# An attention and feed-forward layer on one core: a reordered lead-in, and weight splits moved to the last two head pairs

### What is the reference?

```python
q, k, v = heads(x @ Wq.T), heads(x @ Wk.T), heads(x @ Wv.T)
scores = q @ k.T / sqrt(16)
diff = t[..., None, :] - splat_positions            # t is q or k; 8 splats for each head
gauss = exp(-0.5 * sum(diff * diff) / exp(log_scales) ** 2)
dirp = tanh(sum(diff * directions / (norm(directions) + 1e-8)))
splat = (amp * qg) @ kg.T + dir_strength * (amp * qg * qd) @ (kg * kd).T
guided = scores + position_sensitivity * splat
attn = (1 - blend) * softmax(mask(scores)) @ v + blend * softmax(mask(guided)) @ v
x = layernorm(x + attn @ Wo.T)
x = layernorm(x + keep_2_of_4(silu(x @ w_gate) * (x @ w_up)) @ w_down)
```

### Which lines change?

The features' products read the rounded halves of the projections (three products for one) in place of a float32 copy, which is gone; the square's product stays in float32. The score scale moves into the exponential and into the query feature's factor. Features are made for both queries and keys of the first 512 tokens, then of the second. The first pair's stacks are filled by token half: SyncE issues the projections' first half and the first head's features, GpSimd the projections' second half and the second head's features; the row maxima of the first half start when its loads are there. The low halves of features move from GpSimd to VectorE. The mask of a head's own columns becomes a constant (`own`). The values are made at the end of the lead-in. The tokens load in four parts. The eight weight splits move from every second step of pairs 5 and 6 to the first four steps of the second query group in pairs 6 and 7.

```diff
-    A_FIRST = ([("xt", 0), ("xt", 1), ("wt", 0), ("xt", 2), ("xt", 3), ("wt", 1)]
-               + [("proj", 0, w, hf) for w in range(2) for hf in range(2)] + [("bt", 0), ("bt", 1)]
-               + [(k, 0, w, hf) for w in range(2) for hf in range(2) for k in ("gauss", "dirp")])
+    A_FIRST = ([("xt", 0), ("xt", 1), ("wt", 0), ("wt", 1), ("xt", 2), ("xt", 3), ("proj", 0, 0, 0), ("proj", 0, 1, 0),
+                ("proj", 0, 0, 1), ("bt", 0), ("proj", 0, 1, 1)]
+               + [(k, 0, w, hf) for hf in range(2) for w in range(2) for k in ("gauss", "dirp")])
+    A_LATER = ([("proj", 1, w, hf) for w in range(2) for hf in range(2)] + [("wt", 2), ("wt", 3), ("bt", 1), ("v", 0)]
+               + [(k, 1, 0, hf) for hf in range(2) for k in ("gauss", "dirp")] + [("v", 1)]
+               + [(k, 1, 1, hf) for hf in range(2) for k in ("gauss", "dirp")] + [("v", 2), ("v", 3)])
...
+    early_rows = [it for it in row_items(0) if it[3] < TPG]
+    late_rows = [it for it in row_items(0) if it[3] >= TPG]
+    before = [use("proj", 1, 0, 0), use("proj", 1, 0, 1)]
+    for u in (("proj", 1, 1, 0), ("proj", 1, 1, 1), ("wt", 2), ("wt", 3), ("bt", 1), ("v", 0)):
+        before += early_rows[:2] + [use(*u)]
+        del early_rows[:2]
+    for f in range(TPG, len(features)):
+        before += late_rows[:3] + [use("gauss", *features[f]), use("dirp", *features[f])] + late_rows[3:6] + [("lo", f)]
...
+        def first_base(queue, done, w, hf):
+            queue.wait_ge(reused[0], 3)
+            queue.wait_ge(a_act, A_ACT[a_index[("proj", 0, w, hf)] + 1])
+            queue.wait_ge(a_dve, A_DVE[a_index[("proj", 0, w, hf)] + 1])
+            for hh in range(2):
+                stack(queue, 0, hh, ("bq", "bk")[w], done[hf][hh], slice(hf * BANK, hf * BANK + BANK))
+        def first_features(queue, done, hh):
+            for f in range(4):
+                _, w, hf = features[f]
+                queue.wait_ge(feat_h, f + 1)
+                queue.wait_ge(feat_l, f + 1)
+                stack(queue, 0, hh, ("fq", "fk")[w], done[hf][hh], slice(hf * BANK, hf * BANK + BANK))
...
-            sp.wait_ge(reused[0], 3)
-            for w, base, feature in ((0, "bq", "fq"), (1, "bk", "fk")):
...
+            for w in range(2):
+                first_base(sp, st_sp, w, 0)
+            first_features(sp, st_sp, 0)
...
-            for n in range(8):
-                c, w, hf = n // 4, n // 2 % 2, n % 2
-                cols = slice(hf * BANK, hf * BANK + BANK)
-                pool.wait_ge(feat_h, n + 1)
-                pool.tensor_tensor(feat_lo[w][:, c, cols], gauss[c][w][:, cols], feat_hi[w][:, c, cols].bitcast(F32),
-                                   ALU.subtract).then_inc(feat_l, 1)
...
+            for w in range(2):
+                first_base(pool, st_pool, w, 1)
+            first_features(pool, st_pool, 1)
+            pool.wait_ge(a_pe, a_index[("dirp", 0, 1, 1)] + 1)
+            pool.wait_ge(feat_l, 4)
+            for b in range(1, NB):
+                constant_rows(b)
...
-                if s >= SPP * (PAIRS - 3) + 4 and s % 2 == 0 and work:
+                if steps[s][0] >= PAIRS - 2 and TPG <= s % SPP < 2 * TPG and work:
                     m, (n, src, hi, lo) = work.pop(0)
                     split(m, n, src, hi, lo)
...
-                               ACT.Exp).then_inc(exp_done, 1)
+                               ACT.Exp, scale=SCALE).then_inc(exp_done, 1)
...
-                    pe.matmul(ps[:, bank, :], bt[:, c, 0], lin[c][w][:, cols], start=True, stop=False)
-                    mm = pe.matmul(ps[:, bank, :], bt[:, c, 2], sq[c][w][:, cols], start=False, stop=True)
...
+                    mm = three(ps[:, bank, :], (bt_hi[:, c, j], bt_lo[:, c, j]),
+                               (base_hi[w][:, c, cols], base_lo[w][:, c, cols]), True, kind == "dirp")
+                    if kind == "gauss":
+                        mm = pe.matmul(ps[:, bank, :], bt_sq[:, c], sq[c][:, w, cols], start=False, stop=True)
...
+            def feature_low(f):
+                c, w, hf = features[f]
+                cols = slice(hf * BANK, hf * BANK + BANK)
+                dve.wait_ge(feat_h, f + 1)
+                dve.tensor_tensor(feat_lo[w][:, c, cols], gaussian(c, w, cols), feat_hi[w][:, c, cols].bitcast(F32),
+                                  ALU.subtract).then_inc(feat_l, 1)
...
-                    link(dve.tensor_scalar(dirp[c][w][:, cols], dirp[c][w][:, cols], spk[:, c, 11 if w == 0 else 9:][:, 0:1],
-                                           spk[:, c, 10:11], ALU.mult, ALU.add))
```

More of the change, by code:

```diff
@@ L84, in row_items @@
     def row_items(p):
-        return [("max", p, hh, i, c, v, nv) for hh in range(KC) for i in range(T)
+        groups = [range(TPG * g, TPG * (g + 1)) for g in range(G)] if p == 0 else [range(T)]
+        return [("max", p, hh, i, c, v, nv) for tiles in groups for hh in range(KC) for i in tiles
                 for c, piece in enumerate(row_pieces(i))
@@ L107, in build_kernel @@
-    A_USES = A_FIRST + A_LATER
[L108 to L117, removed]
@@ new lines, in build_kernel, with use @@
+    A_USES = A_FIRST + A_LATER
+    A_BANK = [n % 7 for n in range(len(A_FIRST))] + [NR + n % NR for n in range(len(A_LATER))]
+    A_READ = {"xt": "ad", "wt": "ad", "bt": "ad", "proj": "ad", "gauss": "a", "dirp": "a", "v": "a"}
+    features = [u[1:] for u in A_USES if u[0] == "dirp"]
+    a_index = {u: n for n, u in enumerate(A_USES)}
+    def use(*u):
+        return ("a", a_index[u])
+    early_rows = [it for it in row_items(0) if it[3] < TPG]
+    late_rows = [it for it in row_items(0) if it[3] >= TPG]
@@ L121, in build_kernel @@
+    before += (early_rows + late_rows + [("rows", 0), use("v", 2), ("turn_max", 0)] + nexts[:LEAD // 2] + [use("v", 3)]
+               + nexts[LEAD // 2:])
     at_step = [[] for _ in steps]
@@ L154, in build_kernel @@
     vector_items = before + [it for here in at_step for it in here] + after
-    ring = [it for it in vector_items if it[0] not in ("rows", "a")]
+    ring = [it for it in vector_items if it[0] not in ("rows", "a", "lo")]
     ring_at = {it: r for r, it in enumerate(ring)}
@@ L232, in build_kernel @@
         early = ExitStack()
[L233 to L240, removed]
+        sq = [sb("sq0", [P, 2, S], F32, early)]
+        gauss = [sb("gauss0", [P, 2, S], F32, early)]
+        dirp = [sb("dirp0", [P, 2, S], F32, early)]
+        sb("spare", [P, 2, S], F32, early)
         w_hi = sb("w_hi", [P, 3, KC, D], F32R, early)
@@ L271, in build_kernel @@
         wins = sb("wins", [P, 4, BANK], BF16)
-        x_loaded = [sem(f"x_loaded{n}") for n in range(2)]
+        x_loaded = [sem(f"x_loaded{n}") for n in range(4)]
         w_loaded, spl_loaded = [sem(f"w_loaded{n}") for n in range(4)], sem("spl_loaded")
@@ L284, in build_kernel @@
         st_loaded = [[sem(f"st_loaded{b}{hh}") for hh in range(2)] for b in range(NB)]
+        st_sp = [[sem(f"st_sp{hf}{hh}") for hh in range(2)] for hf in range(2)]
+        st_pool = [[sem(f"st_pool{hf}{hh}") for hh in range(2)] for hf in range(2)]
         m_loaded = sem("m_loaded")
@@ L321, in loads @@
         def loads(b, count):
-            return 16 * (12 * count + max(count - 1, 0))
+            return 16 * (13 * (count - 1) if b == 0 else 12 * count + (count - 1))
         A_ACT, A_DVE = counted(A_USES, A_READ, "a"), counted(A_USES, A_READ, "d")
         F_ACT, F_DVE = counted(F_USES, F_READ, "a"), counted(F_USES, F_READ, "d")
-        a_index = {u: n for n, u in enumerate(A_USES)}
         f_index = {u: n for n, u in enumerate(F_USES)}
@@ L342, in build_kernel, with stack @@
         block = ctx.enter_context(nc.Block())
+        def stack(queue, p, hh, part, done, cols=slice(0, S)):
+            b, h = p % NB, 2 * p + hh
+            c, r = h // HPC, HD * (h % HPC)
+            for dst, src, row in {"bq": ((q_st, base_hi[0], BASE), (q_st, base_hi[0], BASE + HD), (q_st, base_lo[0], BASE + 2 * HD)),
+                                  "bk": ((k_st, base_hi[1], BASE), (k_st, base_lo[1], BASE + HD), (k_st, base_hi[1], BASE + 2 * HD)),
+                                  "fq": ((q_st, feat_hi[0], FEAT), (q_st, feat_hi[0], FEAT + HD), (q_st, feat_lo[0], FEAT + 2 * HD)),
+                                  "fk": ((k_st, feat_hi[1], FEAT), (k_st, feat_lo[1], FEAT + HD), (k_st, feat_hi[1], FEAT + 2 * HD))}[part]:
+                queue.dma_start(dst[b][row:row + HD, hh, cols].bitcast(F32),
+                                src[r:r + HD, c, cols].bitcast(F32)).then_inc(done, 16)
+        def first_base(queue, done, w, hf):
[10 more added lines that the diff above has]
+                stack(queue, 0, hh, ("fq", "fk")[w], done[hf][hh], slice(hf * BANK, hf * BANK + BANK))
         @block.sync
@@ L347, in _, with tokens, weights @@
             xv = X[0].rearrange("(t p) d -> p t d", p=P)
[L348 to L362, removed]
+            def tokens(n):
+                sp.dma_start(x_sb[:, 2 * n:2 * n + 2, :], xv[:, 2 * n:2 * n + 2, :]).then_inc(x_loaded[n], 16)
```

(111 more changed lines are left out.)

171 lines of the change are left out of this document (56 added, 115 removed).

### Where does the old version spend its time?

How to read it: one execution, slowest core, us unless ns; L and a number is a source line. 1 busy time by engine, 2 the same in 40 slices (tenths; PEclk the granted TensorE clock), 3 DMA queues, 4 the chain that set the end, 5 groups by cost and what they waited for, 6 DMA issues and landing times.

```text
span 444.3 us, 6639 instructions
## 1 busy us (share of the span) xinstructions
PE 403.9 (91%) x2218; PEld 262.5 (59%) x2218; DVE 320.1 (72%) x909; ACT 234.6 (53%) x452; POOL 112.7 (25%) x146
## 2 busy tenths in 40 slices
PE   6782799779999999999999999779988989999995
PEld 6530775356556556556566566346534558888884
DVE  1944579985879988989979789646801436999956
ACT  2833245324656757666667577435766675544200
POOL 8207601311032032031230320966341020000000
PEclk9988699855999999999999999958998999999999
DMA  6014665100006225135044056400000000000002
GB/s 191 4 32 65 100 104 94 30 4 1 0 16 97 38 39 93 19 61 86 2 80 69 5 95 167 165 5 0 2 5 0 2 0 1 0 1 1 1 1 94
DMA packets 12106, 19.69 MB, mean 44 GB/s; under 512 B 5076, under 2 KB 8148, under 8 KB 12072
## 3 DMA queue, kind: packets, MB, share of 16 engines
q1 hardware_dynamic: 10296, 18.97, 21.6%
q0 software_dynamic: 768, 0.28, 0.3%
q10 hardware_dynamic: 1008, 0.02, 0.1%
HBM read 5.26 MB, written 1.05 MB: 14 GB/s over the span
## 4 chain that ended last, share of the span: by engine, by line
PE 71%; DVE 9%; DMA 5%; issue 4%; ACT 4%; SPq 3%; POOL 3%; ACTq 1%; DVEq 0%
PE ps L889 17%; PE ps L863 14%; PE ps L828 14%; PE ps L799 6%; PE ps L699 4%; PE ps L701 4%; PE ps L700 4%; SPq L361 3%; ACT pr L647 2%; DVE ps L1163 2%; PE ps L850 2%; DMA q_st<-m_t 2%; DMA sc<-L_attn_gsa_strength_dram 2%; PE ps L758 1%; DMA raw<-in_L_ffn_w_gate_dram 1%
## 5 line engine op out<-in xcount | busy, mean ns | idle before, releaser
L647 ACT ACTIVATE pr<-ps 128x512 f32<-128x512 f32 (+2 forms) x320 | 158.8, 561 | 105.6 <-PE ps L889 103.3
L1163 DVE CUSTOM_DVE_ANT_0 ps<-ps,causal 128x512 f32<-128x512 f32 (+3 forms) x256 | 146.0, 613 | 41.5 <-PE ps L828 39.5
L828 PE MATMUL ps<-k_st,q_st 115*128 115x512 f32 (+5 forms) x384 | 128.1, 391 | 14.7 <-issue 11.3
L889 PE MATMUL ps<-q_st,k_st 67*128 67x512 f32 (+7 forms) x384 | 133.6, 392 | 4.2 <-DMA q_st<-m_t 4.0
L889 PEld LDWEIGHTS ps<-q_st,k_st 67*128 67x128 f32 (+1 forms) x384 | 72.8, 203 | 76.5 <-ACT pr L647 39.5
L828 PEld LDWEIGHTS ps<-k_st,q_st 65*128 65x128 f32 (+1 forms) x384 | 74.1, 208 | 31.3 <-issue 14.8
L863 PE MATMUL ps<-pr,vx 128*32 128x512 f32 (+3 forms) x768 | 86.8, 526 | 3.0 <-POOL pr L491 2.0
L491 POOL TENSOR_SCALAR_AFFINE_SELECT pr<-pr 128x512 f32<-128x512 f32 x64 | 40.5, 634 | 117.1 <-ACT pr L647 117.0
L1156 DVE TENSOR_REDUCE mpart<-ps 128x2 f32<-128x256 f32 (+2 forms) x96 | 55.0, 597 | 8.9 <-PE ps L828 8.8
L1163 DVE DVE_READ_ACCUMULATOR2_ANT mpart<- 128x1 f32 x256 | 36.0, 141 | 0.0
L863 PEld LDWEIGHTS ps<-pr,vx 128*32 128x32 f32 x768 | 15.7, 110 | 26.6 <-ACT pr L647 17.6
(11 more groups left out here) (168 smaller groups left out, 500.1 us busy)
## 6 DMA issues: line engine op xcount, KB each, us to landing
q_st<-base_hiq SPq DMA_DIRECT2D x32, 64.0 KB
q_st<-feat_hiq SPq DMA_DIRECT2D x32, 64.0 KB
k_st<-base_hik SPq DMA_DIRECT2D x32, 64.0 KB
k_st<-feat_hik SPq DMA_DIRECT2D x32, 64.0 KB
x_sb<-_attn_hidden_states_dram SPq DMA_DIRECT2D x2, 512.0 KB, 5.2
q_st<-base_loq SPq DMA_DIRECT2D x16, 64.0 KB
q_st<-feat_loq SPq DMA_DIRECT2D x16, 64.0 KB
k_st<-base_lok SPq DMA_DIRECT2D x16, 64.0 KB
```

The costliest lines, as they stand in the source:

```text
L647: act.activation(pr[:, s % NP, 2 * hh + vs[0]:2 * hh + vs[-1] + 1, d:BANK], src, ACT.Exp).then_inc(exp_done, 1)
L828: mm = pe.matmul(ps[:, slot, at:at + n], q_st[b][0:rows, hh, i * P:(i + 1) * P], k_st[b][0:rows, hh, first:first + n], start=(v == v0), st ...
L889: mm = pe.matmul(ps[:, bank, j * width:(j + 1) * width], k_st[b][0:rows, hh, kt * P:(kt + 1) * P], q_st[b][0:rows, hh, q:q + width], start ...
L1163: ins = dve.tensor_tensor_reduce(out=ps[:, slot, at:at + n], in0=ps[:, slot, at:at + n], in1=causal[:, BANK - n:BANK], scale=1.0, scalar=- ...
```

### What were the times without the change?

| what | value |
|---|---|
| time, median of 2 runs | 446.74 us (442.94 to 450.54) |
| the profiled execution's own time, and its span | 446.02 us, 444.3 us |
| busy: PE, DVE, ACT, POOL | 403.9, 320.1, 234.6, 112.7 us |
| chain that ended last: PE, DVE, DMA, issue, ACT | 71%, 9%, 5%, 4%, 4% |
| one 128x512 product of two rounded halves (L699), mean | 405 ns |
| first weight split on POOL: high half (L480), low half (L482) | 1.19 us, 1.58 us |

### What did the forecast say?

Transforms, stack loads and row maxima bound the kernel until the attention steps, later TensorE and its waits. Lead-in minus 11 us and splits minus 7 us sum to minus 18 us: 428 us, range 417 to 440 us.

### What happened to the run time?

The kernel now needs 5.7% less time.

The new kernel takes 419.04 us (median of 11 runs, 415.40 to 420.04) against 446.64 us for the kernel before (10 runs, 439.39 to 453.19). The ratio is 0.943, 95% interval 0.938 to 0.948, so the change is faster by 5.7%. The ratio leaves out runs more than 1.5% above a kernel's fastest; 419.04 divided by 0.943 puts the runs of before that it keeps near 444 us, so the gain is about 25 us. The two profiled executions, 446.02 and 417.36 us, lie a little further apart: their spans are 444.3 and 415.6 us, 28.7 us.

A forecast was written before the change was run, and what follows sets the result against it.

The forecast's parts named there:

- the lead-in: Stretch before the attention steps: earlier first maxima, VectorE's saving and costlier feature products together give minus 11 us.
- the splits: Weight splits moved to where no masks are due and the load has landed: minus 7 us.
- the clock's part: At the splits' old place, granted clock 0.77: moving them returns about 4 us of clock beside 5 us of idle.
- The first maximum: In the lead-in, first row maxima need only two of four features: near 37 us instead of 47.5, minus 10 us.
- The wait of 10.60 us: In the lead-in, nothing runs between last tanh and first row maximum, because both halves of the first stacks must land.
- The larger products: Features' products in the lead-in grow nearly 1 us a feature, two features on the path: plus 2 us.
- VectorE was to save 3 us: In the lead-in, products no longer beside GpSimd take 0.75 us instead of 1.83, some three times: minus 3 us.

### Why was the prediction right, and where it was off?

The forecast was 428 us within 417 to 440, made of 11 us from the lead-in and 7 us from the splits. The measured 419.04 us lies inside and the direction was right; the gain of about 25 us was larger than the 18 us forecast, because the clock's part was mis-sized. That the two terms came out near their sizes is in part luck: the lead-in's 11 us are made of other parts than forecast, and with the weight splits left in their old place the rest of the change still takes 420.75 us.

**Main cause.** Of the 28.7 us between the two traces, 10.8 us come from the lead-in sending the first pair's maxima earlier (81.0 us in place of 91.8 us). The other 17.9 us come from TensorE no longer falling to 1.2 GHz for long, twice, and from the stall ahead of the second fall; some 2 us of them are a shorter fall behind pair 7 (118.8 us at a mean clock of 0.99 in place of 120.9 us at 0.97). The run that shows this is the kernel before with only two edits, the splits moved and TensorE kept busy by extra transposes at the end of the old lead-in: it took 428.06 us, and from the maxima to the end it needed 334.3 us, where the new kernel needs 334.6 and the kernel before 352.5 us. Nothing else in the change, neither the values at the end nor the score scale in the exponential, shortens the steps: the four pairs between take 123.1 to 123.2 us in all eight traces. What in the change removed each fall is shown less well. The long second fall is absent when only the splits move (433.65 us) and also when all but the splits changes (420.75 us, ratio 0.947 against 0.943 for the whole), each as its one trace shows, so the worths of the two halves overlap and do not add up. Ahead of the first steps the new kernel falls too: its clock is 0.50 from 76 to 78 us and 1.00 again from 80 us, before its first step at 84.45 us; TensorE multiplies for the values there from 76.20 us, and no run tested whether that brings the clock back.

**The step that failed: the clock behind the lead-in.** The sum counted the lead-in as 11 us and no more. It left out that the idling between the last maxima lowers the clock for the steps that follow: before, TensorE was busy 7.99 of 12 us from 84 to 96 us, the clock fell at about 85 us, and the 16 us from 96 us on ran at a granted clock of 0.50. The row was there to be read. With extra transposes alone (54 products in place of 19 from 84 to 96 us), and the maxima sent at the same time, the way from pair 0's to pair 1's maxima took 28.6 us in place of 36.0; in the new kernel it took 29.9 us. That is 6 us that the sum lacked. The Trainium skill, TensorE: Matmul & The Clock Gate, Part 1, says that the gate sets the clock by how busy TensorE has recently been, to one of two states; the trace with the extra transposes agrees that keeping TensorE busy keeps the full clock (1.00 in place of 0.50).

**The splits.** Forecast: 7 us, of which 5 us idle and 4 us clock less 2 us given back. The mechanism was there in the kernel before: TensorE waited for masks and for the maxima's transfer, 2.84 us for the latter, behind splits on GpSimd. Its clock term was too small: a granted clock of 0.77 over 30 us is 13.8 us at 0.50, which cost 6 to 7 us and not 4 (an estimate from that row). In the old kernel the move alone was worth about 12 us (433.65 us, ratio 0.971), since the second fall lasted from about 290 to 304 us; in the new kernel, putting the splits back cost only 1.7 us (420.75 us; by the ratios 0.947 and 0.943 it is about the same), which is not clear of the runs' spread. The place itself is worth little: pair 5's interval loses 5.2 us there, the next one wins 2.2 us back, and the stretch behind pair 7 another 1.5 us. That stretch goes by the clock and not by the splits: it takes 117.1 to 117.2 us in the three traces with a clock of 1.00 there, one of them with the splits moved.

The price depends on whether the stall starts a long fall of the clock: nearly 14 us at 1.2 GHz in the kernel before, some 3.5 us with the splits put back, and the interval from pair 6 to 7 took 35.6 us in the one and 29.8 us in the other. The two stalls differ. In the kernel before, TensorE idled 4.8 us between 284 and 292 us, behind masks and a transfer; with the splits put back it idled 2.7 us, behind VectorE's small operations, which ran long beside the split. The old kernel with extra transposes alone shows the latter stall and the short fall too. The first split started 26.9 us after pair 5's maxima in the kernel before and 26.3 us after in the other two; that this shift or the longer idling makes the fall long is open, as no run changed either alone.

**The lead-in.** Its 11 us were right in sum (10.8 us) and wrong in the parts. The first maximum was forecast 10 us earlier because it would need half of the loads; it came 16.1 us earlier (31.4 in place of 47.5 us), and starting on half of the loads gave only 3.75 us of that, as the run that waits for both halves shows (first maximum at 35.18 us, 422.55 us in all). In that run the last of the four low halves was ready at 30.8 us in place of 40.5 us, which is 9.8 us, and the rest of the loads then took 4.4 us in place of 7.0, about 2.5 us. Of the 9.8 us, 6.6 us are features that start earlier (17.48 in place of 24.04 us), which the sum did not hold.

The wait of 10.60 us was also read wrongly: it was not only for both halves to land, but for one queue. In the kernel before, SyncE issued 18 transfers back to back from 36.28 to 47.53 us. The key projections, ready at 23.0 us, went out behind the query features, and the key features, ready at 40.5 us, only from 43.84 us (start us, us, instruction):

```profile
36.28 1.14 SPq L361 DMA_DIRECT2D q_st<-feat_hiq  x2
...
43.84 0.53 SPq L361 DMA_DIRECT2D k_st<-feat_hik  x1
...
46.94 0.59 SPq L361 DMA_DIRECT2D k_st<-feat_hik  x1
```

The second queue is what the halves need: a transfer of half the size takes as long to issue, 0.59 us on SyncE, and there are twice as many; with all of them on SyncE the second half's maxima could not start before 47.9 us and the kernel took 425.23 us.

The larger products were to cost 2 us on the path, and cost nothing there. The products of rounded halves are listed with 0.40 us each but start every 0.23 us, so the seven of a feature take 2.26 us (19.81 to 22.07 us) where the three float32 ones took 2.58 us (28.27 to 30.85 us), both at a granted clock of 1.00. TensorE after, then before:

```profile
19.81 0.40 PE L736 MATMUL ps<-base_hik,bt_hi 128*128 128x512 f32 x1
...
22.07 0.39 PE L736 MATMUL ps<-base_hiq,bt_hi 128*128 128x512 f32 x1
```

```profile
28.27 1.02 PE L758 MATMUL ps<-lin,bt 128*128 128x512 f32 x2
...
30.85 1.02 PE L758 MATMUL ps<-lin,bt 128*128 128x512 f32 x2
```

**What was given back.** VectorE was to save 3 us until the maxima were sent. The stretch from the first maximum to their sending grew instead, from 44.3 to 49.6 us. The products without GpSimd beside them did fall, from 1.83 to 0.75 us, but VectorE no longer paces the stretch: it was busy 38.59 of 44.3 us before and 35.04 of 49.6 us after, while it waited 11.2 us for rounded halves from ScalarE, which stood in order behind the next feature's products on TensorE, and those behind row maxima that waited for VectorE. This is read from the waits of the new kernel from 40 to 82 us (columns: who waited for whom; us in total, times, longest), whose rows close the circle. No run took it apart from the other thing that changed there, the mean granted clock of the stretch, which fell from 0.89 to 0.83:

```profile
ACT gauss L643 <- PE ps L798: 15.6, 4, 7.4
...
DVE feat_loq L1092 <- ACT feat_hiq L607: 6.7, 2, 4.0
DVE feat_lok L1092 <- ACT feat_hik L607: 4.5, 1, 4.5
...
PE ps L870 <- DVE mpart L1225: 4.7, 8, 1.8
```

### What carries over to other kernels?

Read the granted clock behind every stretch in which TensorE idles, and price the following work at the level shown there: here two stalls of a few microseconds cost more afterwards than they idled. Before a stage is rebuilt, see what a few idle-time products or a moved stall give by themselves; here they gave some 18 us in the old kernel (428.06 us, against 445.72 us for the kernel before on that chip), where the whole change gave about 25 us. Splitting a transfer to start earlier multiplies its issues: count them, here at 0.59 us each, against the queue that has to take them. And take the time of a row of products from their starts, not from the sum of their listed times.

### What did the hardware show beyond expectation?

The clock's return is uneven. In the kernel before, TensorE was at 1.2 GHz from about 85 to 112 us, the last 16 us of it with its row busy throughout, and at 0.51 from 292 to 304 us, again busy throughout; with the splits put back in the new kernel it returned after some 3.5 us, as it did in the old kernel with extra transposes alone. No run here explains the difference.

A subtraction on VectorE of 128x16 values took 1.53 us beside the subtraction of a weight split on GpSimd, where it took 0.18 us ahead of that in the kernel before; TensorE waited 2.37 us behind it and its neighbours.

SyncE's issue of a 32 KB transfer between tiles took 0.59 us, as did one of 64 KB, and GpSimd's 0.48 us; the landing took 2.0 to 2.8 us. The Trainium skill, DMA: Bandwidth & Descriptors, section Issuing engines are not separate DMA queues, says that starting transfers from several engines "will only save the time on the sequencer it takes to initiate the DMA, which is usually small relative to the DMA itself". The first half agrees with the runs; here that time was not small, for 48 issues in one queue made the maxima 8.0 us later.
